# Eight-core token tower: in_ffn_g as one row, key and value weights loaded first, late gathers inside the batch loop, extrema by TensorE and VectorE, own queries by transposes

### Which function is being tuned?

```python
h = jnp.einsum('bsh,ho->bso', jnp.take(embeddings, x, axis=0), project_kernel)   # 8 x 256 tokens, 128 -> 256
h = h + attn(layernorm(h))      # 32 heads of 8: qkv with relu, vk = v_pad^T k, (vk q) / (sum + 1e-15), projection + bias
h = h + ffn(layernorm(h))
# ffn, heads of 16, REG = 5:
q, k, v = split(x @ W_qkv)
q_n  = q[:, REG:] / norm(q[:, REG:]);  qg_n = q_g / norm(q_g)     # q_g = g_info[0], 256 numbers
sim  = (qg_n * q_n).sum(-1).mean(-1)                              # one number per token, all 8 batches
sim  = (sim - sim.min()) / (sim.max() - sim.min())                # extrema over all batches
pos  = sim > 0.9
# softmax over keys with pos, and with not pos; each query takes the one of its own class, the 5 registers the mean
```

### What was edited?

One row of in_ffn_g, load order, gathers, extrema and own queries.

- The vector `guide` (in_ffn_g) is loaded into one partition and not into 128, and normalised there; a TensorE product with ones spreads it. It and `fq` are loaded from ScalarE's queue. The key and value columns of the attention weights come first on the other queue, then the query columns.
- The fold of the attention weights is three products of 256 columns and not one of 512 and one of 256, and TensorE's and VectorE's orders in the setup are new: keys and values first, the guided columns later. The copies of `tok` and `aproj_t` move into batch 1 of the loop.
- The gathers of batches 3 to 7 stand between GpSimd's other work of the loop.
- The own queries are not a product with the first third of `ffn_qkv`; they are the guided queries `gq` of batch 0, scaled by `rs2`, and transposed. Only the key and value columns are loaded again.
- The extrema over partitions: GpSimd's all-reduce is gone. Two products with the identity turn the two columns, and VectorE reduces 2 x 128. The extrema of the first seven batches are taken ahead of the last. The class rows are bf16, and fewer steps make them.

```diff
...
+        FOLDS = ((BK, slice(C, 2 * C)), (BK + 1, slice(2 * C, 3 * C)), (BQ, slice(0, C)))
...
-            sp.dma_start(guide[:, :], ffn_g.unsqueeze(0).to_broadcast([P, C])).then_inc(g_in, 16)
-            sp.dma_start(fq[:, :, 0:C], ffn_qkv[:, 0:C].rearrange("(k p) n -> p k n", p=P)).then_inc(fq_in, 16)
-            sp.dma_start(aproj_b[:, :, :], attn_proj_bias.rearrange("(k p) n -> p k n", p=P)).then_inc(projb_in, 16)
             sp.dma_start(aqkv[:, :, C:3 * C],
                          attn_qkv_t[:, C:3 * C].rearrange("(k p) n -> p k n", p=P)).then_inc(akv_in, 16)
+            sp.dma_start(aqkv[:, :, 0:C], attn_qkv_t[:, 0:C].rearrange("(k p) n -> p k n", p=P)).then_inc(aq_in, 16)
+            sp.dma_start(aproj_b[:, :, :], attn_proj_bias.rearrange("(k p) n -> p k n", p=P)).then_inc(projb_in, 16)
...
             sp.wait_ge(const_pool, 4)
-            sp.dma_start(aqkv[:, :, 0:C], attn_qkv_t[:, 0:C].rearrange("(k p) n -> p k n", p=P)).then_inc(aq_in, 16)
...
+            sp.dma_start(b_attn[:, :], attn_bias.unsqueeze(0).to_broadcast([P, C])).then_inc(bias_in, 16)
+            sp.dma_start(fkv[:, :, :], ffn_qkv[:, C:3 * C].rearrange("(k p) n -> p k n", p=P)).then_inc(fkv_in, 16)
...
-            for b in range(3, NB):
-                gather(b)
...
+            gather(3)
             add_guided_bias(1)
+            gather(4)
             add_guided_bias(2)
...
+            gather(5)
             add_guided_bias(3)
...
+            second_of_ffn(0)
+            gather(6)
+            add_guided_bias(4)
+            gather(7)
             second_of_ffn(1)
-            add_guided_bias(4)
...
-            pool.wait_ge(ext_ready, 2)
-            nc.gpsimd.partition_all_reduce(exta[:, :], ext[:, :], P, RMAX).then_inc(exta_ready, 1)
...
+            act.dma_start(guide[:, :], ffn_g.unsqueeze(0)).then_inc(g_in, 16)
+            act.dma_start(fq[:, :, 0:C], ffn_qkv[:, 0:C].rearrange("(k p) n -> p k n", p=P)).then_inc(fq_in, 16)
...
+            act.wait_ge(gram_mm, 1)
+            nc.scalar.activation(gram[0], ps[:, BD, 0:P], ACT.Copy).then_inc(gram_hi, 1)
+            first_of_qkv(0)
+            first_of_qkv(1)
+            act.wait_ge(g_sum, 1)
+            nc.scalar.activation(guide_nrm[:, :], guide_sum[:, :], ACT.Sqrt).then_inc(g_root, 1)
+            first_of_qkv(2)
             save_embeddings(0)
...
-            act.wait_ge(tok_in, 16)
-            nc.scalar.activation(w_tok[0][:, :], tok[:, :], ACT.Copy).then_inc(tok_hi, 1)
-            act.wait_ge(projt_in, 16)
-            nc.scalar.activation(w_aproj[0][:, :, :], aproj_t[:, :, :], ACT.Copy).then_inc(projt_hi, 1)
...
+                    act.wait_ge(tok_in, 16)
+                    nc.scalar.activation(w_tok[0][:, :], tok[:, :], ACT.Copy).then_inc(own_hi, 1)
+                    act.wait_ge(projt_in, 16)
+                    nc.scalar.activation(w_aproj[0][:, :, :], aproj_t[:, :, :], ACT.Copy).then_inc(own_hi, 1)
...
+                    act.wait_ge(ln2_scale, 1)
+                    for t in range(T):
+                        nc.scalar.activation(q2[:, t, :], gq[:, 0, t, 0:C], ACT.Copy,
+                                             scale=rs2[:, t:t + 1]).then_inc(q2_made, 1)
...
-            dve.wait_ge(g_root, 1)
-            nc.vector.reciprocal(guide_rnrm[:, :], guide_nrm[:, :]).then_inc(g_step, 1)
-            dve.wait_ge(g_step, 2)
-            nc.vector.scalar_tensor_tensor(out=by_head(guide_unit[:, :]), in0=by_head(guide[:, :]), scalar=1.0 / FH,
-                                           in1=guide_rnrm[:, :].unsqueeze(2).to_broadcast([P, FH, FD]),
-                                           op0=ALU.mult, op1=ALU.mult).then_inc(g_step, 1)
...
-            dve.wait_ge(g_step, 3)
-            nc.vector.tensor_tensor(fq_guide[:, :, :], fq[:, :, 0:C],
-                                    guide_unit[:, :].unsqueeze(1).to_broadcast([P, KC, C]),
-                                    ALU.mult).then_inc(fqg_step, 1)
+            nc.vector.tensor_tensor(fq_half[:, :], fq[:, 0, 0:C], fq[:, 1, 0:C], ALU.add).then_inc(halved, 1)
...
             dve.wait_ge(gram_hi, 1)
-            nc.vector.tensor_tensor(gram[1], ps[:, BH, 0:P], gram[0].bitcast(F32),
+            nc.vector.tensor_tensor(gram[1], ps[:, BD, 0:P], gram[0].bitcast(F32),
                                     ALU.subtract).then_inc(gram_lo, 1)
-            dve.wait_ge(fqg_step, 2)
-            nc.vector.tensor_reduce(fq[:, :, C:GW], fq_guide[:, :, :].rearrange("p k (h d) -> p k h d", h=FH),
-                                    axis=AX.X, op=ALU.add).then_inc(fqg_ready, 1)
-            dve.wait_ge(projb_in, 16)
-            nc.vector.tensor_copy(bias_rep[:, :, :],
-                                  aproj_b[:, :, C:C + 1].to_broadcast([P, KC, P])).then_inc(brep_ready, 1)
+            second_of_qkv(0)
+            second_of_qkv(1)
+            def guide_to_unit():
+                dve.wait_ge(g_root, 1)
+                nc.vector.reciprocal(guide_rnrm[:, :], guide_nrm[:, :]).then_inc(g_step, 1)
+                dve.wait_ge(g_step, 2)
+                nc.vector.scalar_tensor_tensor(
+                    out=by_head(guide_unit[:, :]), in0=by_head(guide[:, :]), scalar=1.0 / FH,
+                    in1=guide_rnrm[:, :].unsqueeze(2).to_broadcast([1, FH, FD]),
+                    op0=ALU.mult, op1=ALU.mult).then_inc(g_step, 1)
+            def centre_queries():
+                dve.wait_ge(mean_mm, 2)
+                nc.vector.tensor_tensor(fq[:, :, 0:C], fq[:, :, 0:C],
+                                        ps[:, BX, 0:C].unsqueeze(1).to_broadcast([P, KC, C]),
+                                        ALU.subtract).then_inc(fqg_step, 1)
             def second_of_embeddings(b):
                 dve.wait_ge(emb_hi, b + 1)
                 nc.vector.tensor_tensor(emb_t[1][:, b, :], ps[:, BH, 0:S], emb_t[0][:, b, :].bitcast(F32),
                                         ALU.subtract).then_inc(emb_lo, 1)
-            def second_of_qkv(i, cols):
-                dve.wait_ge(qkvemb_hi, i + 1)
-                nc.vector.tensor_tensor(qkv_emb[1][:, cols], ps[:, BK + i, 0:cols.stop - cols.start],
-                                        qkv_emb[0][:, cols].bitcast(F32), ALU.subtract).then_inc(qkvemb_lo, 1)
+            def guided_columns():
+                dve.wait_ge(fqg_step, 1)
+                dve.wait_ge(g_spread, 1)
+                nc.vector.tensor_tensor(fq_guide[:, :, :], fq[:, :, 0:C],
+                                        ps[:, BV, 0:C].unsqueeze(1).to_broadcast([P, KC, C]),
+                                        ALU.mult).then_inc(fqg_step, 1)
+                dve.wait_ge(fqg_step, 2)
+                nc.vector.tensor_reduce(fq[:, :, C:GW], fq_guide[:, :, :].rearrange("p k (h d) -> p k h d", h=FH),
+                                        axis=AX.X, op=ALU.add).then_inc(fqg_ready, 1)
+                dve.wait_ge(projb_in, 16)
+                nc.vector.tensor_copy(bias_rep[:, :, :],
+                                      aproj_b[:, :, C:C + 1].to_broadcast([P, KC, P])).then_inc(brep_ready, 1)
...
+            dve.wait_ge(sim_ready, NB - 1)
+            nc.vector.tensor_copy(sim_all[0:REG, 0:(NB - 1) * T:T],
+                                  sim_all[0:REG, 1:(NB - 1) * T:T]).then_inc(reg_fixed, 1)
+            dve.wait_ge(reg_fixed, 1)
+            before = sim_all[:, 0:(NB - 1) * T]
+            nc.vector.tensor_reduce(ext_part[:, 0:1], before, axis=AX.X, op=ALU.max)
+            nc.vector.tensor_reduce(ext_part[:, 1 + T:2 + T], before, axis=AX.X, op=ALU.min)
+            nc.vector.tensor_reduce(zsum[:, 0:1], before, axis=AX.X, op=ALU.add).then_inc(part_ready, 1)
+            dve.wait_ge(part_ready, 1)
+            nc.vector.memset(sim_all[0:REG, 0:1], -BIG).then_inc(part_ready, 1)
...
-                    op0=ALU.mult, op1=ALU.add, accum_out=sim_all[:, n:n + 1]).then_inc(last_sim, 1)
...
...
-            nc.vector.tensor_reduce(zsum[:, 0:1], sim_all[:, :], axis=AX.X, op=ALU.add).then_inc(cls_step, 1)
-            nc.vector.tensor_reduce(ext[:, 0:1], sim_all[:, :], axis=AX.X, op=ALU.max).then_inc(ext_ready, 1)
-            nc.vector.tensor_reduce(ext[:, 1:2], sim_all[:, :], axis=AX.X, op=ALU.min,
+            nc.vector.tensor_copy(ext_part[0:REG, 1:2], ext_part[0:REG, 2:3]).then_inc(reg_fixed, 1)
+            dve.wait_ge(reg_fixed, 2)
+            nc.vector.tensor_reduce(ext[:, 0:1], ext_part[:, 0:1 + T], axis=AX.X, op=ALU.max).then_inc(ext_ready, 1)
+            nc.vector.tensor_reduce(ext[:, 1:2], ext_part[:, 1:2 + T], axis=AX.X, op=ALU.min,
                                     negate=True).then_inc(ext_ready, 1)
+            nc.vector.tensor_reduce(zsum[:, 1:2], ext_part[:, 1:1 + T], axis=AX.X, op=ALU.add).then_inc(cls_step, 1)
             dve.wait_ge(cls_step, 1)
-            nc.vector.tensor_scalar(zsum[:, 1:2], zsum[:, 0:1], 0.0, None, ALU.mult).then_inc(zsum_ready, 1)
+            nc.vector.tensor_tensor(zsum[:, 2:3], zsum[:, 0:1], zsum[:, 1:2], ALU.add).then_inc(ext_ready, 1)
```

(106 more changed lines are left out.)

### What does the profiler show before the change?

How to read it: one execution, slowest core, us unless ns; L and a number is a source line. 1 busy time by engine, 2 the same in 40 slices (tenths; PEclk the granted TensorE clock), 3 DMA queues, 4 the chain that set the end, 5 groups by cost and what they waited for, 6 DMA issues and landing times.

```text
span 143.2 us, 2615 instructions; the slowest of 8 cores (134.3 to 143.2 us)
## 1 busy us (share of the span) xinstructions
PE 116.9 (82%) x978; PEld 91.9 (64%) x978; DVE 85.6 (60%) x279; ACT 57.3 (40%) x119; POOL 45.1 (32%) x62
## 2 busy tenths in 40 slices
PE   6617996249999969999999998990509999999972
PEld 6414584239799967999988898880506458654441
DVE  1056243053873999999499979862022455993763
ACT  4000240172643745767478665145001001388610
POOL 3887777950370280513066230000010010110000
PEclk9999999757999999999999999999975555899999
DMA  5799962100000000000020319890000000000002
GB/s 62 82 275 307 191 192 66 37 5 0 2 0 5 0 2 2 5 0 0 5 55 18 106 48 146 113 180 5 0 0 0 8 0 0 6 2 1 0 5 76
DMA packets 7173, 7.18 MB, mean 50 GB/s; under 512 B 828, under 2 KB 6296, under 8 KB 7064
## 3 DMA queue, kind: packets, MB, share of 16 engines
q1 hardware_dynamic: 6376, 5.83, 21.7%
q0 software_dynamic: 512, 1.05, 2.5%
q10 hardware_dynamic: 272, 0.13, 0.3%
HBM read 5.91 MB, written 1.05 MB: 49 GB/s over the span
## 4 chain that ended last, share of the span: by engine, by line
PE 46%; DMA 15%; DVE 14%; issue 9%; SPq 5%; another core or an unknown queue 5%; ACT 3%; POOL 0%; DVEq 0%; POOLq 0%
DMA k_st<-k_image 8%; PE ps L1040 6%; DMA guide<-in_ffn_g 5%; PE ps L1068 4%; PE ps L1346 3%; PE ps L1142 3%; PE ps L1357 3%; SPq L281 3%; PE ps L1076 3%; PE ps L1109 3%; PE ps L1319 3%; DMA k_image<-qk_parts 2%; PE ps L1177 2%; PE ps L1083 2%
## 5 line engine op out<-in xcount | busy, mean ns | idle before, releaser
L320 POOL DMA_INDIRECT emb<-in_embeddings,ids x16 | 15.6, 977 | 5.0 <-issue 3.4
L368 POOL TENSOR_TENSOR gq_part<-gq_part,gq_bias 128x544 f32<-128x544 f32 x6 | 8.2, 1361 | 26.6 <-ACT gq_part L479 26.6
L1040 PE MATMUL ps<-ones 128*128 128x128 f32 x58 | 15.5, 400 | 1.3 <-DVE reg_is L624 1.3
L1040 PEld LDWEIGHTS ps<-ones 128*128 128x128 f32 x58 | 12.2, 283 | 4.3 <-issue 2.7
L956 DVE TENSOR_REDUCE mx<-ps 128x2 f32<-128x512 f32 x16 | 10.6, 690 | 5.2 <-PE ps L1310 3.4
L486 ACT ACTIVATE kv<-ps,rs 128x512 f32<-128x512 f32 x16 | 10.6, 685 | 5.5 <-PE ps L1076 3.0
L598 ACT ACTIVATE ex<-ps 128x522 f32<-128x522 f32 x16 | 9.0, 603 | 1.7 <-PE ps L1346 1.6
L1109 PE MATMUL ps<-vk,q_t 128*128 128x144 f32 x64 | 9.2, 286 | 0.0
L1109 PEld LDWEIGHTS ps<-vk,q_t 128*128 128x128 f32 x64 | 8.5, 191 | 0.0
L1076 PE MATMUL ps<-qkv_emb_hi,emb_t_hi 128*128 128x512 f32 x16 | 7.1, 446 | 0.0
L589 ACT ACTIVATE mrow<-ps 8x261 bf16<-8x261 f32 x4 | 1.5, 371 | 14.1 <-PE ps L1336 14.1
(11 more groups left out here) (257 smaller groups left out, 317.9 us busy)
## 6 DMA issues: line engine op xcount, KB each, us to landing
fqkv<-in_ffn_qkv SPq DMA_DIRECT2D x1, 768.0 KB
aqkv<-in_attn_qkv_t SPq DMA_DIRECT2D x1, 512.0 KB
q_image<-qk_parts SPq DMA_DIRECT2D x6, 64.0 KB
k_image<-qk_parts SPq DMA_DIRECT2D x6, 64.0 KB
q_st<-q_image SPq DMA_DIRECT2D x1, 384.0 KB, 6.2
k_st<-k_image SPq DMA_DIRECT2D x1, 384.0 KB, 8.2
aproj_b<-in_attn_proj_bias SPq DMA_DIRECT2D x1, 257.0 KB
fq<-in_ffn_qkv SPq DMA_DIRECT2D x1, 256.0 KB, 8.1
```

Of the source, the lines that this page charges most:

```text
L320: nc.gpsimd.indirect_dma_start(out=emb[:, n, :], out_offset=None, in_=embeddings, in_offset=bass.IndirectOffsetOnAxis(ap=ids[:, n:n + 1].b ...
L368: nc.gpsimd.tensor_tensor(gq_part[:, b % 3, :, :], gq_part[:, b % 3, :, :], gq_bias[:, :].unsqueeze(1).to_broadcast([P, T, GW]), ALU.add). ...
L1040: mm(ps[:, bank, 0:P], ones[:, :], ones[:, :], start=True, stop=True)
```

### What were the times without the change?

| | before |
|---|---|
| time, median of 3 runs | 146.99 us (146.07 to 147.71) |
| span of the profiled execution, slowest core (core 1) | 143.2 us |
| spans of cores 0 to 3, of cores 4 to 7 (medians) | 142.0 us, 135.6 us |
| PE (TensorE matmul) busy | 116.9 us, 82% of the span |
| DVE (VectorE) busy | 85.6 us, 60% |
| ACT (ScalarE) busy | 57.3 us, 40% |
| POOL (GpSimd) busy | 45.1 us, 32% |
| granted TensorE clock in 40 slices of 3.6 us, tenths of full speed | 9999999757999999999999999999975555899999 |

### What was expected?

The prediction took chains, not one engine, as the bound: loads, then ScalarE and VectorE in the setup, TensorE in the loop, then the extrema. 147 - 6 - 5.5 - 3 - 1 = 131.5, stated as 132 us, range 126 to 139.

### What happened to the run time?

New time over old: 0.906, so faster.

| | before | after |
|---|---|---|
| time, median of 4 runs each, same chip | 146.81 us (146.07 to 147.71) | 133.59 us (132.53 to 134.64) |
| span of the profiled execution, slowest core | 143.2 us (core 1) | 130.8 us (core 3) |
| spans of cores 0 to 3, of cores 4 to 7 (medians) | 142.0, 135.6 us | 128.8, 127.9 us |
| PE, DVE, ACT, POOL busy | 116.9, 85.6, 57.3, 45.1 us | 115.4, 85.3, 58.1, 43.0 us |

The ratio is 0.906, with a 95% interval of 0.892 to 0.919. The profiled execution of the kernel after took 132.53 us. Some executions of a program on eight cores are lengthened, whatever the kernel, by a disturbance that shows on the cores of one die; where an experiment had such executions, the undisturbed ones are named beside the median.

The account below looks back on a forecast made before the run.

Parts of the forecast that it names:

- the setup: Loads and fold before the loop: in_ffn_g as one row and key/value weights first, less time given back, together -6 us.
- the extrema and classes: Tail after the stacks: products and a VectorE reduction replace the all-reduce, classes near 103 us, fewer bf16 products; -5.5 us.
- the clock: Logit blocks after the 4.9 us extrema gap: without the gap, some of the time at half clock comes back, -3 us.
- the own queries: Own-query step: 1.4 us of products become 0.4 us of transposes, -1 us.
- the moved gathers: Late gathers in the loop: they lie on GpSimd, which has room, so 0 us.
- a start some 4 us earlier: Setup: TensorE's start, at 13.0 us before, comes some 4 us earlier with in_ffn_g as one row and key/value weights first.
- a fold 1.5 us shorter: Setup: TensorE's fold of the attention weights, 3.8 us before, becomes about 1.5 us shorter.
- up to 3 us given back: Setup: the 3.5 us stack memset comes earlier without the late gathers and may hold the first variances, costing up to 3 us.
- The way to a slower kernel: Loop and tail: gathers delay guided bias and second weight parts, memset holds first variances, stacks no earlier; 149 us, slower chance 0.02.
- the guided bias and the second parts of the weights: Loop, in the slower case: gathers of about 1 us GpSimd each push these behind their users.

### Why was the prediction right in sum and wrong in two terms?

The prediction said 132 us (126 to 139), as 147 less 6 in the setup, less 5.5 for the extrema and classes, less 3 for the clock, less 1 for the own queries, with nothing for the moved gathers. The kernel went from 146.8 to 133.6 us. The sum was right and two terms of it were not: the setup was put at 6 us, all for earlier loads and a shorter fold, and is worth nothing; the gathers were put at 0 and are worth about 6. That the two errors cancel is luck. The clock was worth 5 and not 3.

**The main cause.** Two parts of the change make the whole gain, each about half: the gathers moved into the loop, and the extrema without GpSimd's all-reduce, with the clock that this wins behind them. With the all-reduce alone put back into the changed kernel, the time was 139.4 us beside 132.05, 7.4 more. With the gathers of batches 3 to 7 alone put back ahead of the loop, it was 137.8 and 139.5 us, 5.8 to 7.5 more. And the kernel before with only the moved gathers and the whole new path of extrema and class rows in it took 130.8 us; its profiled execution was 14.4 us under the kernel before on the same chip, as much as the full change wins on its own.

**The setup, predicted -6, from an earlier fold.** This is the step that failed. Its sum doesn't come out of its own terms either: a start some 4 us earlier and a fold 1.5 us shorter, less up to 3 us given back, are 2.5 to 5.5 us and not 6. The prediction read rightly that the fold would start some 4 us earlier (7.2 us after and 12.0 before at the median core), but this start is worth nothing: the kernel that keeps the old loads, the old fold and the old own queries is as fast. Two things ate it. GpSimd's memset of 3.5 us now runs from 14.0 to 17.5 us on core 0, and VectorE's first variances, 0.17 us long in the kernel with the old setup, lasted 2.57 us beside it; on seven of the eight cores they were held so, and every core scaled its first keys at 17.4 to 18.5 us. The prediction named this hold and gave back up to 3 us for it; with the gathers of batches 3 and 4 back in front, which puts the memset behind the variances, the first product with vk and the stacks came 1 to 2 us earlier, so that is about what it cost. What the prediction didn't name is the work moved from the setup into batch 1: from the first product with vk to the own batch's residual product it is 11.25 us at the median core, 9.2 before and 8.1 in the kernel with the old setup. The changed kernel is 4.4 us ahead of that one at the fold, 0.8 at the first product with vk, and 2.4 behind at the residual product. The order there is a likely reason; which of the moved pieces costs it was not tried.

**The gathers, predicted 0, since GpSimd has room.** GpSimd's load was the wrong thing to look at. Before, all of cores 0 to 3 stood for a while in the setup, 4.1 and 2.5 us on the slowest core with inputs ready, and the profile called the releaser "remote"; cores 4 to 7 had no such wait. The prediction saw this and said that it couldn't tell whether it would go. The timeline of core 3 of the kernel before shows it beside the gathers:

```profile
22.34 0.94 POOL L320 DMA_INDIRECT emb<-in_embeddings,ids  x1 [0.27 <-issue]
23.41 0.69 ACT L486 ACTIVATE kv<-ps,rs 128x512 f32<-128x512 f32 x1 [3.31 <-remote]
...
27.80 0.69 ACT L486 ACTIVATE kv<-ps,rs 128x512 f32<-128x512 f32 x1 [3.71 <-remote]
```

With the gathers put back into the changed kernel the stalls returned, 4.8 to 8.0 us of VectorE's idle time on cores 0 to 3 and none on cores 4 to 7, and so did the difference of the dies (medians of the spans 134.6 and 129.6 us, as 142.0 and 135.6 before; 128.8 and 127.9 after). The metric is the slowest core, so a stall of one die is paid in full. What in a train of gathers stops the other engines is open. That it is only one die goes with a difference that the profile of the changed kernel shows: from its issue to its landing a gather takes 4.5 to 7.6 us on cores 0 to 3 and 2.5 to 2.6 us on cores 4 to 7 (each core's median). Why it does was not tried.

**The extrema and classes, predicted -5.5.** The path was read rightly. From the stacks' landing to the first logit block the median core took 10.5 us before and 6.4 after, some 4.2 less; 2.5 are the all-reduce's, by the run that put it back, and the rest goes with the bf16 class products and the fewer steps, which were not tried apart. On the slowest cores of the two profiles the same stretch shrank by 5.0 us. Whether an all-reduce placed ahead of the stacks' copy would have done as well was not tried: on core 1 before, its inputs were ready at 97.8 us, and GpSimd turned to it only behind the copy at 99.6.

**The clock, predicted -3.** Right in kind, too small, and its place only half right. On the slowest core before, the clock fell in the pause for the extrema, as the prediction said. On the others it had fallen earlier, about when the stacks landed (0.58 of full from 95 to 100 us on core 4), and it still does after the change (0.56 from 94 to 99). What changed is how long it stays down. On that core 4 TensorE was busy before for 1.9 us of the stretch from 100 to 105, and the clock was at 0.50 until 115; after, TensorE was busy throughout from 99 on, and the clock was 0.76 to 104 and full from there. From the first logit block to the last addition the median core took 29.5 us before and 24.7 after, 4.8 less, and 29.6 with the all-reduce put back. The slowest core after is the exception: its clock fell to 0.50 once more from 104 to 109, and it needed 27.7 us. In the Trainium skill, page "TensorE: Matmul & The Clock Gate", section "What's actually happening", the clock has the two levels 1.2 and 2.4 GHz; the 0.50 and 1.00 of these stretches are these two.

**The own queries, predicted -1.** From the own batch's residual product to the transposes of the last mix the median core took 50.8 us before and 49.9 after, 0.9 less. But what the tail waits for are the stacks, and from the same product to their landing it took 57.9 us before and 58.1 after, so no gain from this part reached the time in these profiles. Its own share was not measured apart.

**The way to a slower kernel, 149 us.** It had three parts. The hold of the first variances came true on seven cores; the guided bias and the second parts of the weights were not late enough to matter, and the stacks landed 1.8 us earlier at the median core and not later.

### What carries over to other kernels?

When a profile shows engines standing with inputs ready and a releaser that it can't name, look at what else runs at that moment on the other engines and try moving that; here it was worth as much as the largest change on the path. An earlier start is worth nothing if what follows it takes longer: here a 3.5 us memset held VectorE on seven of eight cores, and work moved behind the setup took the rest of the 4 us. A pause of TensorE ahead of a stage that TensorE sets is paid twice, once as the wait (2.5 us) and once more in the clock of the stage behind it (4.9 us).

### What did the runs show of the hardware?

- Ten indirect gathers in a row, one per 1.2 us from 13.4 to 25.3 us, go with stalls of TensorE, VectorE and ScalarE on cores 0 to 3 alone, of up to 8.6 us; four in a row that end at 18 us go with none. In every kernel with all of these gathers in the loop a single wait of 1.7 to 1.8 us was left on core 1 (in two of them on core 3 as well), at 32 to 38 us.
- An indirect gather landed 4.5 to 7.6 us after its issue on cores 0 to 3 of the changed kernel and 2.5 to 2.6 us after it on cores 4 to 7; with the old setup and the gathers in the loop it was 7.4 and 7.5 us on cores 1 and 2 and 2.6 to 3.0 on cores 4 to 7 (medians of a core's gathers).
- A GpSimd memset held a VectorE instruction on two columns: 2.57 us and not 0.17 us, ended when the memset did (17.49 and 17.47 us). The Trainium skill, page "SBUF — State Buffer", section "Who interferes with whom", says that the two engines share a pair of ports which one holds for a whole instruction while the other is blocked, and that `tensor_scalar` is among the VectorE operations that can ask for it; the trace agrees.
- GpSimd's all-reduce of a 128 x 2 tile kept the path for 6.0 us while its row shows 0.37 us of work; two products with the identity and a VectorE reduction of 0.43 us do the same, and end 2.1 us after the start of the stacks' copy (core 3).
- With the pause for the all-reduce behind the pause at the stacks, TensorE's clock stayed at 0.50 for 17 to 24 us on seven of the eight cores before, and as long with the all-reduce put back (core 4: to about 115 us in both). With the first pause alone it was down for 3 to 7 us on seven of the eight cores. On the eighth, the slowest core of the changed kernel, it was at 0.50 again from 104 to 109 us, though TensorE had been busy in all of the 5 us before (5.00 of 5.00 us, clock 0.84).
